# Part of the edge gathers moved from the perceptron stage into the first attention, and the attention's copies and products reordered

### Which function is being tuned?

```python
d = gelu(layer_norm(x @ Wd1 + bd1, g1, b1))          # x here: 3 coordinates of each edge
d = gelu(layer_norm(d @ Wd2 + bd2, g2, b2))
logits = w1[target] - w2[source] + d                 # w1, w2, w3 = features @ W1, W2, W3
seg_max = segment_max(logits, target)
e = exp(logits - seg_max[target])
a = e / segment_sum(e, target)[target]
out = segment_sum(a * (w3[source] + d), target)
x = layer_norm(x + out)
```

### Which lines change?

Forty groups are gathered in the perceptron stage as before. The last ten are gathered in the attention stage, by GpSimd through a ring of its own; the queue engine waits for their stores before the loop step that loads the first of them (the twentieth step of 25). The combined index goes to a tile of its own, `far`, so that `dst` stays and VectorE's wait for the gathers and its copy are gone; two weight tiles are freed before the attention to make room. In the attention ScalarE copies the turned rows of step `q + 1` ahead of the decay's exponential of step `q`, and TensorE forms the logits of both groups, with a signal of their own, ahead of the values.

```diff
-        k.far = k.dst
+        k.far = k.sb("far", [P, NT], I32)
...
-                assert 2 * ITERS % RING == 0
-                trips = 2 * ITERS // RING
+                assert EARLY % RING == 0
+                trips = EARLY // RING
...
-                for n in range(RING):
-                    dve.wait_ge(landed[n], 16 * 2 * CT * (2 * ITERS // RING))
-                v.tensor_copy(k.far[:, :], far[:, :])
...
+EARLY = 40
...
+            @block.gpsimd
+            def _(pool):
...
+                with pool.Fori(0, late) as j:
+                    for n in range(RING):
+                        at = bass.ds((j * RING + (EARLY + n)) * CT, CT)
+                        gp.tensor_copy(idx[n][:, 0:CT], k.src[:, at])
+                        gp.tensor_copy(idx[n][:, CT:2 * CT], k.dst[:, at]).then_inc(columns, 1)
+                        pool.wait_ge(columns, j * RING + (n + 1))
+                        pool.sem_inc(passed, 1)
+                        for t in range(CT):
+                            for h in range(2):
+                                gp.indirect_dma_start(
+                                    out=brought[n][:, (2 * t + h) * C:(2 * t + h + 1) * C], out_offset=None, in_=a["x"],
+                                    in_offset=bass.IndirectOffsetOnAxis(ap=idx[n][:, h * CT + t:h * CT + t + 1], axis=0),
+                                    bounds_check=bound, oob_is_err=False).then_inc(landed[n], 16)
...
-                with sp.Fori(0, ITERS // 2 - 1) as j:
+                only_early = (EARLY // 2 - 2) // 2
+                with sp.Fori(0, only_early) as j:
+                    step(2 * j + 1, 2 * j, 1)
+                    step(2 * j + 2, 2 * j + 1, 0)
+                for n in range(RING):
+                    sp.wait_ge(stored[n], 16 * late)
+                with sp.Fori(only_early, ITERS // 2 - 1) as j:
...
                             t.matmul(pL[b][:, :], k.w_logit[:, :], XF[b][:, :], start=True, stop=False,
                                      skip_group_check=True)
+                            pe.wait_ge(mlp_in[w][b], seen(q, w, 64))
+                            t.matmul(pL[b][:, :], twice[:, :], V[w][b][low, :], start=False, stop=True,
+                                     skip_group_check=True).then_inc(e["logits"], 1)
+                        for b in range(2):
                             reuse(pe, e["weighed"], 2 * q)
                             t.matmul(pV[b][:, :], k.w_value[:, :], XF[b][:, :], start=True, stop=False,
                                      skip_group_check=True)
-                            pe.wait_ge(mlp_in[w][b], seen(q, w, 64))
-                            t.matmul(pL[b][:, :], twice[:, :], V[w][b][low, :], start=False, stop=True,
-                                     skip_group_check=True)
...
+                def flatten(q):
+                    for b in range(2):
+                        act.wait_ge(e["turned"], last_of(q, b))
+                        s.activation(XF[b][:, :], pA[b][:, :], ACT.Copy).then_inc(e["ends"], 1)
...
-                    for b in first:
-                        act.wait_ge(e["turned"], last_of(q, b))
-                        s.activation(XF[b][:, :], pA[b][:, :], ACT.Copy).then_inc(e["ends"], 1)
...
+                    if q is not None and more:
+                        flatten(q + 1)
                     for b in first:
                         act.wait_ge(e["diffs"], last_of(q, b))
                         s.activation(A[b][:, :], A[b][:, :], ACT.Exp).then_inc(e["decay"], 1)
...
                         dve.wait_ge(e["weights"], last_of(r, b))
+                        dve.wait_ge(e["products"], last_of(r, b))
...
-                        dve.wait_ge(e["products"], last_of(q, b))
+                        dve.wait_ge(e["logits"], last_of(q, b))
```

More of the change, by code:

```diff
@@ L126, in build @@
         k.wd1 = k.sb("wd1", [100, C])
-        k.wd2 = k.sb("wd2", [P, P])
-        k.bd2 = k.sb("bd2", [P, CT, C])
         k.col = k.sb("col", [P, 8])
@@ L158, in build @@
         k.t5 = k.dram("t5", (2 * EP, C)); k.d5 = k.t5
-        k.far = k.dst
+        k.far = k.sb("far", [P, NT], I32)
         with nc.sbuf_tensor("pieces", [NT // 2, 2, 2, P], F16) as k.pieces, \
                 nc.sbuf_tensor("pivot", [NT // 2, 2], F32) as k.pivot, \
-                nc.sbuf_tensor("sixty4", [NT // 2, 1], F16) as k.sixty4:
+                nc.sbuf_tensor("sixty4", [NT // 2, 1], F16) as k.sixty4, \
+                nc.sbuf_tensor("wd2", [P, P], F32) as k.wd2, \
+                nc.sbuf_tensor("bd2", [P, CT, C], F32) as k.bd2:
             index_stage(nc, k, a)
@@ L453, in mlp_and_gram_stage @@
         landed = [g.sem(f"landed{n}") for n in range(RING)]; stored = [g.sem(f"stored{n}") for n in range(RING)]
-        far = g.sb("far", [P, NT], I32)
+        far = k.far
         quarter = -(-2 * ITERS // 4)
@@ L542, in _ @@
                     trip(j)
-                keep(2 * ITERS - 2, RING - 2, trips)
-                keep(2 * ITERS - 1, RING - 1, trips)
+                keep(EARLY - 2, RING - 2, trips)
+                keep(EARLY - 1, RING - 1, trips)
                 for n in range(RING):
@@ L1033, in attention_stage @@
         d1_out = g.pair("d1_out"); same_in = g.pair("same_in")
-        e = {n: g.sem(n) for n in ("starts", "turned", "ends", "anew", "products", "maxed", "diffs", "weights", "decay", "weighed", "summed", "back",
+        e = {n: g.sem(n) for n in ("starts", "turned", "ends", "anew", "logits", "products", "maxed", "diffs", "weights", "decay", "weighed", "summed", "back",
                                    "shifted", "ratio", "added", "sum", "cen", "sq", "sumsq", "ln", "dev", "norm", "masked",
@@ L1037, in attention_stage @@
         low, high = slice(0, C), slice(C, P)
+        RING = 5
+        brought = [g.sb(f"brought{n}", [P, 2 * CT * C]) for n in range(RING)]
+        idx = [g.sb(f"idx{n}", [P, 2 * CT], I32) for n in range(RING)]
+        landed = [g.sem(f"landed{n}") for n in range(RING)]; stored = [g.sem(f"stored{n}") for n in range(RING)]
+        columns = g.sem("columns"); passed = g.sem("passed")
+        assert (2 * ITERS - EARLY) % RING == 0
+        late = (2 * ITERS - EARLY) // RING
         def seen(q, w, per):
@@ L1052, in attention_stage, with keep @@
         with nc.Block() as block:
+            @block.gpsimd
+            def _(pool):
+                gp = nc.gpsimd
+                bound = pool.to_reg(N - 1)
+                def keep(i, n, j):
+                    pool.wait_ge(landed[n], 16 * 2 * CT * j + 16 * 2 * CT)
+                    gp.dma_start(one_of(k.xg, i), brought[n][:, :]).then_inc(stored[n], 16)
+                with pool.Fori(0, late) as j:
[11 more added lines that the diff above has]
+                                    bounds_check=bound, oob_is_err=False).then_inc(landed[n], 16)
+                        if n >= 2:
+                            keep(j * RING + (EARLY + n - 2), n - 2, j)
+                    for n in range(RING - 2, RING):
+                        keep(j * RING + (EARLY + n), n, j)
+                    for n in range(RING):
+                        pool.wait_ge(stored[n], 16 * j + 16)
             @block.sync
@@ L1152, in _, with step @@
                 s.preload_act_table_set(LN_EXP)
-                def step(q, r, w):
+                def flatten(q):
+                    for b in range(2):
+                        act.wait_ge(e["turned"], last_of(q, b))
+                        s.activation(XF[b][:, :], pA[b][:, :], ACT.Copy).then_inc(e["ends"], 1)
+                def step(q, r, w, more=True):
                     first = [] if q is None else range(2)
                     second = [] if r is None else range(2)
-                    for b in first:
-                        act.wait_ge(e["turned"], last_of(q, b))
-                        s.activation(XF[b][:, :], pA[b][:, :], ACT.Copy).then_inc(e["ends"], 1)
                     for b in first:
@@ L1199, in step @@
                         s.activation(L[b][:, :], L[b][:, :], ACT.Exp).then_inc(e["weights"], 1)
-                schedule(act, step)
+                flatten(0)
+                step(0, None, 0)
+                with act.Fori(0, ITERS // 2 - 1) as j:
+                    step(2 * j + 1, 2 * j, 1)
+                    step(2 * j + 2, 2 * j + 1, 0)
+                step(ITERS - 2, ITERS - 3, 1)
+                step(ITERS - 1, ITERS - 2, 0, more=False)
+                step(None, ITERS - 1, 1)
             @block.vector
```

### What does the profiler show before the change?

The page is one execution under the profiler, slowest core; times in us unless marked ns, Lnnn a source line. Parts: engine busy times, 40 slices in busy tenths (PEclk is TensorE's granted clock), DMA queues, the critical chain, the costliest instruction groups (busy, mean ns, idle before and its releaser), DMA issues. The chain is left out here.

```text
span 3659.3 us, 57714 instructions
## 1 busy us (share of the span) xinstructions
PE 2526.7 (69%) x14612; PEld 1757.0 (48%) x14612; DVE 2488.4 (68%) x4815; ACT 1712.5 (47%) x3962; POOL 1942.1 (53%) x2015
## 2 busy tenths in 40 slices
PE   2787660265565667778699768999899998998000
PEld 2776550132333455566455345666566665665000
DVE  6998960399989344466489875577656665888653
ACT  2566750144444000465477611566556664777221
POOL 4787777300000777000288723888565544786776
PEclk9888955677777666788799877999999998999555
DMA  4997351233222444465433246565555544343111
GB/s 121 320 314 252 103 152 45 69 86 83 75 83 57 93 94 97 100 138 128 113 103 107 76 87 131 153 174 163 157 138 141 137 131 108 109 115 88 49 47 30
DMA packets 790711, 436.02 MB, mean 119 GB/s; under 512 B 522781, under 2 KB 686983, under 8 KB 790608
## 3 DMA queue, kind: packets, MB, share of 16 engines
q1 hardware_dynamic: 735420, 363.81, 36.3%
q0 software_dynamic: 55200, 71.14, 8.0%
HBM read 240.42 MB, written 195.30 MB: 119 GB/s over the span
## 5 line engine op out<-in xcount | busy, mean ns | idle before, releaser
L1368 POOL DMA_INDIRECT g_W<-t,g_cols x400 | 461.6, 1154 | 242.1 <-PE g_pS L2875 118.5
L529 POOL DMA_INDIRECT mg_brought<-in_x,mg_idx x400 | 440.9, 1102 | 147.7 <-issue 106.7
L1356 POOL COPY me_cols<-dst 128x8 int32 (+1 forms) x25 | 6.0, 239 | 510.9 <-ACTq L1780 510.9
L1368 POOL DMA_INDIRECT ou_W<-t,ou_cols x200 | 219.3, 1096 | 58.0 <-issue 43.1
L3407 POOL DMA_INDIRECT de_V<-t,de_cols x200 | 216.1, 1081 | 53.4 <-issue 40.2
L3091 POOL DMA_INDIRECT out<-ou_F,ou_ways x200 | 199.9, 1000 | 77.5 <-issue 53.3
L1368 POOL DMA_INDIRECT me_W<-t,me_cols x200 | 206.3, 1032 | 58.1 <-issue 46.0
L1113 PE MATMUL at_pL<-at_XF,w_logit 128*128 128x512 f32 x100 | 80.2, 895 | 174.1 <-ACT at_XF L1159 174.1
L1356 POOL COPY de_cols<-pos 128x8 int32 (+1 forms) x25 | 6.0, 242 | 334.3 <-POOLq L82 334.1
L1869 DVE TENSOR_TENSOR_SCAN me_S<-same,me_S,me_pA 64x512 f32<-64x512 f32 (+1 forms) x50 | 63.6, 1272 | 146.6 <-PE me_pA L1836 145.4
L1108 PE MATMUL at_pA<-ident,at_W 128*128 128x128 f32 x200 | 28.4, 286 | 170.9 <-DMA at_W<-xg 169.6
(11 more groups left out here) (576 smaller groups left out, 8659.0 us busy)
## 6 DMA issues: line engine op xcount, KB each, us to landing
mg_x<-in_x SPq DMA_DIRECT2D x97, 256.0 KB
t<-mg_z SPq DMA_DIRECT2D x97, 256.0 KB, 3.8
x1T<-mg_zt SPq DMA_DIRECT2D x97, 256.0 KB
xg<-mg_brought POOLq DMA_DIRECT2D x50, 256.0 KB, 3.0
at_W<-xg SPq DMA_DIRECT2D x50, 256.0 KB
at_V<-mlp SPq DMA_DIRECT2D x200, 64.0 KB
t<-up_X SPq DMA_DIRECT2D x100, 128.0 KB
t<-g_HS SPq DMA_DIRECT2D x50, 256.0 KB
```

Source lines behind the costliest of these rows:

```text
L529: gp.indirect_dma_start(out=brought[n][:, (2 * t + h) * C:(2 * t + h + 1) * C], out_offset=None, in_=a["x"], in_offset=bass.IndirectOffset ...
L1368: nc.gpsimd.indirect_dma_start(out=slot(w, b, t), out_offset=None, in_=table, in_offset=bass.IndirectOffsetOnAxis(ap=cols[w][:, c:c + 1], ...
```

### What were the times without the change?

| | us |
|---|---|
| median of 3 runs (3675.73 to 3688.04) | 3676.93 |
| the profiled execution, its own time | 3660.91 |
| its span in the profile | 3659.3 |
| perceptron stage ends (VectorE's last work there) | 681.8 |
| attention stage begins, after the barrier | 692.5 |
| GpSimd begins the stage after the attention | 1192.4 |

### What did the forecast say?

The prediction took GpSimd's gathering to bound the perceptron stage's end and VectorE to be the attention's busiest engine. It summed 3676.9 - 118.7 (gathers) - 33 (attention waits) = 3525 us, range 3505 to 3548 us.

### Did it help?

Change in run time: +0.39%.

The change makes the kernel slightly slower: 3691.08 us (median of 30 runs, 3670.29 to 3708.32) against 3677.08 us (30 runs, 3666.67 to 3688.04). The ratio is 1.0039, 95% interval 1.0027 to 1.0051. Nothing of the forecast gain of 152 us is left.

What follows compares the result with a forecast made beforehand.

Steps and rivals of the forecast that it cites:

- forecast gain of 152 us: Whole kernel: 118.7 us from the perceptron stage's end plus 33 us from the attention, off 3676.9 us.
- Moving the gathers: End of the perceptron stage: ten groups fewer at 11.87 us each take 118.7 us off; GpSimd, idle in the attention, absorbs them.
- Reordering the attention: Attention stage: logits ahead of values, from rows copied earlier, take 33 us off VectorE's waits, with a ceiling of 38.8 us.
- that for TensorE's products: VectorE's wait in the attention, 27.2 us: logits formed ahead of values should end it.
- the wait for the reciprocals of the sums: VectorE's wait in the attention, 11.6 us: most should end, since TensorE turns the sums back earlier.
- The strongest way to end slower: Attention: gathers' packets delay loads or last stores come late, VectorE stands over 152 us, about 3700 us; slower given 0.01.

### Why was the prediction wrong?

**Moving the gathers: right.** The forecast took ten groups at 11.87 us off the end of the perceptron stage, 118.7 us, and held the gathers to be free in the attention. With the gathers alone moved the kernel took 116.4 us less than before (3561.36 against 3677.74 us), and the attention took 499.8 us, against 499.7 before.

**Reordering the attention: wrong in sign.** The forecast took 33 of VectorE's 38.8 us of waits away. The attention grew by 132.6 us instead (499.7 to 632.3), which ate the 125.8 us by which it began earlier in the profiled runs. Of the two waits, that for TensorE's products ended as forecast (27.2 to 1.2 us). The step that failed is the other: the wait for the reciprocals of the sums, 11.6 us, was to go for the most part, since TensorE would turn the sums back earlier. TensorE turned them back later, 16.00 us after the start of a step's products instead of 7.39 in the steps read, and this wait grew to 169.6 us. Behind that step stood a term that the forecast put at nothing without giving a reason: that TensorE's matmuls would last no longer in the new order than in the old. It did not look at which matmuls ran side by side, nor at what clock.

**The main cause is the clock: with the 64-row matmuls parted, TensorE ran its products at 1.2 GHz in 23 of 25 steps.** In the old order the two 64-row matmuls of a group ran at the same time on the two halves of the array's rows; in the new one a matmul on 128 rows stands between them. With the change, TensorE worked for 22.96 of 23.00 us and was still granted 1.2 GHz, and VectorE waited 169.6 us for what comes behind the products. With the change complete, and only the 64-row matmuls replaced by 128-row matmuls with zero weights in the other half, in the same order and with none sharing the array, the granted clock in the attention rose from 0.57 to 0.80, and the kernel took 3530.83 us instead of 3691.08. That single edit is worth 160 us.

**The new order does not always run at the low clock.** In the first two steps of the attention the changed kernel ran the same products at 2.4 GHz, all but the first of them; those of the second step took 8.43 us. After the idle time ahead of the third step the clock was low, and the products with the 64-row matmuls parted did not raise it. Which property of these products does that is open: both cures, the 128-row matmuls and the pairs, also cut the number of changes between 128 and 64 rows, and no run has 64-row matmuls side by side on the same half of the array.

**The lost sharing of the array matters little once the clock is high.** With the 64-row matmuls paired again across the two groups, the attention took 466.6 us, against 468.3 with 128-row matmuls that share nothing. The Trainium skill, "TensorEngine Tiling (Array Packing)", section "Key Properties", says that tiles of the array can execute matmuls in parallel; the trace agrees, with 64-row matmuls starting 0.01 us apart at 0.69 us each.

**The forecast was otherwise near.** With the pairs kept in the new order, the two waits fell from 38.8 to 1.6 + 1.1 us, the attention shrank by 499.7 - 466.6 = 33.1 us, and the kernel took 3521.86 us, against the 3525 us that were predicted for the change itself. The early copy and the early logits together do what was expected of them; it is a kernel that the forecast did not describe, so this does not make the forecast right.

**The strongest way to end slower was named wrongly.** The forecast saw the danger in the gathers' packets or in a late last store. Neither appeared: with the gathers alone moved the attention took 499.8 us. The danger lay in TensorE's own order: put into the kernel before by itself, the new order made it 213.6 us slower (3892.07 against 3678.43 us).

### What carries over to other kernels?

Before matmuls are reordered, look in the timeline for small ones that start at the same time on different rows of the array, and keep them side by side; or pair them with another group's, as here. Idle time of TensorE at its present clock is no reserve until it is known that the clock stays: compare the granted clock of the stretch, not only the busy share. Where a matmul on half of the rows has no partner, padding it with zero weights to all rows may be the cheaper form, as it was here.

### What did the runs show of the hardware?

A TensorE without a gap is not by itself granted its high clock. In f32 products that alternate between 128 and 64 rows, two instructions each, it stayed at 1.2 GHz for 23 us on end; with all on 128 rows the clock rose within some 3 to 6 us of the start of each step's products (two instructions fell from 2.05 to 1.02 us). Once the clock was high, the same alternating products kept it for the 8.50 us of a step (granted clock 1.00).

The Trainium skill, "TensorE: Matmul & The Clock Gate", section "What's actually happening", says that the gate goes by how busy TensorE has recently been. The busy time that the profile shows does not settle it in this case: 22.96 busy of 23.00 us at 0.50. What else the chip weighs was not measured beyond these kernels.

In the profiled run after the change, the stage behind the attention began 6.9 us later than before, while the whole span was 3677.8 - 3659.3 = 18.5 us longer. The other 11.6 us lie in stages whose work the change leaves as it was. The medians differ by 14.0 us and single runs of the change spread over 38 us, so this remainder was not pursued.
